# Token shift folded into doubled projections, a re-staged first recurrence, and high halves copied by ScalarE

**Profiler page.** One profiled execution on the slowest core, in us unless ns is written; L12 is line 12 of the kernel. 1 busy time (PEld: TensorE's weight loads), 2 busy tenths in 40 slices (PEclk: granted clock), 3 DMA queues, 4 the chain that ended last, 5 costly groups with the idle time before them and its releaser, 6 DMA issues.

```text
span 2178.3 us, 32383 instructions
## 1 busy us (share of the span) xinstructions
PE 1721.9 (79%) x11002; PEld 1285.1 (59%) x11002; DVE 1453.5 (67%) x2617; ACT 862.5 (40%) x1906; POOL 609.5 (28%) x591
## 2 busy tenths in 40 slices
PE   3673677889996799999999997895114999977874
PEld 1352365557673388887888884474112788745542
DVE  7996568499996565655565656798875422237886
ACT  2330017378883233332233330485221344334443
POOL 0132113233322354544445441231114300012111
PEclk8775789999997699999999998998556899988986
DMA  6000000000000234343333410000002000010000
GB/s 264 0 1 0 5 0 1 20 29 0 0 1 32 53 109 111 106 113 101 84 114 105 111 50 0 3 2 25 0 0 78 1 0 0 2 76 1 10 10 20
DMA packets 25962, 89.20 MB, mean 41 GB/s; under 512 B 5348, under 2 KB 5862, under 8 KB 23974
## 3 DMA queue, kind: packets, MB, share of 16 engines
q1 hardware_dynamic: 25894, 88.31, 13.5%
HBM read 85.16 MB, written 2.62 MB: 40 GB/s over the span
## 4 chain that ended last, share of the span: by engine, by line
PE 63%; DVE 19%; issue 9%; ACT 6%; POOL 3%; DVEq 0%; DMA 0%; POOLq 0%; ACTq 0%; SPq 0%
PE ps L1831 17%; PE ps L1844 8%; PE ps L324 5%; PE ps L1015 5%; PE ps L2150 4%; PE ps L2131 4%; PE ps L1046 3%; PE ps L1024 3%; ACT WORK L1188 2%; PE ps L1065 2%; DVE h L254 1%; PE ps L1422 1%; PE ps L675 1%; DVE stats L243 1%; PE ps L308 1%
## 5 line engine op out<-in xcount | busy, mean ns | idle before, releaser
L1831 PE MATMUL ps<-hT_all,moe_cut 128*128 x1536 | 381.9, 398 | 0.0
L1831 PEld LDWEIGHTS ps<-hT_all,moe_cut 128*128 128x128 f32 x1536 | 281.8, 189 | 62.2 <-issue 3.0
L1188 ACT ACTIVATE WORK<-WORK 128x64 f32<-128x64 f32 (+1 forms) x896 | 250.7, 363 | 18.1 <-DVE WORK L1103 18.0
L1868 POOL TENSOR_TENSOR moe_cut<-bits,ones 128x512 fp32r<-128x512 f32 (+1 forms) x128 | 138.6, 1082 | 286.7 <-PE ps L1844 197.3
L1844 PEld LDWEIGHTS ps<-moe_cut,moe_in_cut 128*128 128x128 f32 x1536 | 199.6, 188 | 14.0 <-DVE moe_in_cut L1725 2.9
L1844 PE MATMUL ps<-moe_cut,moe_in_cut 128*128 128x256 f32 x1536 | 202.6, 281 | 2.5 <-DVE moe_in_cut L1725 2.5
L1725 DVE TENSOR_TENSOR moe_in_cut<-WORK,moe_in_cut 128x512 fp32r<-128x512 f32 x128 | 143.7, 1122 | 87.9 <-ACT moe_in_cut L1763 87.9
L1015 PE MATMUL ps<-WORK 128*128 128x512 f32 x320 | 169.2, 615 | 11.5 <-POOL WORK L1234 8.9
L1718 DVE TENSOR_TENSOR WORK<-WORK 128x512 f32<-128x512 f32 x128 | 88.7, 693 | 129.4 <-ACT WORK L1761 129.4
L1763 ACT CAST moe_in_cut<-WORK 128x512 fp32r<-128x512 f32 x128 | 79.4, 621 | 204.8 <-DVE WORK L1722 204.8
L282 POOL TENSOR_TENSOR veps<-mv,epsilons 128x4 f32<-128x4 f32 x44 | 21.4, 487 | 493.3 <-DVE mv L247 493.0
(11 more groups left out here) (362 smaller groups left out, 3679.7 us busy)
## 6 DMA issues: line engine op xcount, KB each, us to landing
WORK<-moe_wT SPq DMA_DIRECT2D x128, 256.0 KB, 4.0
bits<-moe_weights SPq DMA_DIRECT2D x64, 384.0 KB, 4.3
WORK<-w_in SPq DMA_DIRECT2D x4, 1024.0 KB, 6.9
LATE<-w3f SPq DMA_DIRECT2D x1, 3072.0 KB, 13.0
ctx<-ctx_in SPq DMA_DIRECT2D x1, 2048.0 KB, 17.2
LATE<-f SPq DMA_DIRECT2D x1, 2048.0 KB, 22.4
ctxT<-ctxT_in SPq DMA_DIRECT2D x1, 2048.0 KB, 30.2
out<-x SPq DMA_DIRECT2D x4, 512.0 KB, 2.6
```

The source lines that it names most:

```text
L1188: ins = act.activation(row_of, row_of, ACT.Exp, bias=att_max[:, k % 4, a:a + 1])
L1831: ins = pe.matmul(ps[:, bank, :], cut[:, a, first:first + P], hT_parts[b][:, c, bass.ds(at, N)], start=(c == 0 and (a, b) == (0, 1)), stop ...
L1868: pool.tensor_tensor(high, moe_slot[n][:, part], ones[:, 0:1].to_broadcast([P, width]), ALU.mult)\
```

**Starting point.**

- median of 3 runs: 2176.74 us (2173.16 to 2176.82)
- profiled execution, its own time: 2180.07 us
- its span in the trace: 2178.3 us
- mean granted TensorE clock: 0.872 of full speed
- TensorE matmul busy: 1721.9 us (79%)
- VectorE busy: 1453.5 us (67%)
- ScalarE busy: 862.5 us (40%)
- GpSimd busy: 609.5 us (28%)

**Task.**

```python
def _L0_attn_ref(x, Wk, Wv, Wr, Wo, tm_k, tm_v, tm_r, time_decay, time_first, ln_g, ln_b):
    xx = shift(x)                       # the step before, zero at the first step
    k = (x * tm_k + xx * (1 - tm_k)) @ Wk.T
    v = (x * tm_v + xx * (1 - tm_v)) @ Wv.T
    r = sigmoid((x * tm_r + xx * (1 - tm_r)) @ Wr.T)
    y = layernorm(wkv(time_decay, time_first, k, v)) * ln_g + ln_b
    return (r * y) @ Wo.T
# wkv: the stabilised scan over steps, with a running maximum and two exponentials a step
# third sub-layer: x @ (sum of 8 factors / sqrt(8)); sixth: 64 experts, top 8 of them;
# ninth: 8 experts, 2 chosen from the sum of the router's logits over all rows
```

**Patch.**

- First sub-layer: the mixing leaves VectorE. ScalarE scales each of the weights Wk, Wv, Wr once by tm (in place) and once by 1 - tm (into a second buffer), and each projection is the sum of two products, of the turned group and of the same buffer one step earlier (rwkv_hT has a zero column before each sequence).
- First sub-layer: the output's normalisation, gate and output projection of group g - 1 move into the turn of group g, with statistics and a gate buffer of their own; the loops are unrolled. The values leave through the banks of the keys.
- The eight factors are summed by TensorE as products with the identity, behind the second sub-layer's matmuls, and scaled by ScalarE.
- Sixth and ninth sub-layers: ScalarE copies each turned group a second time from PSUM as the high half; GpSimd only subtracts.

```diff
+        rwkv_hT = LATE[:, GB * D:GB * D + SHIFTED_N].rearrange("p (c j t) -> p c j t", c=KC, j=GB)   # t is T + 1
+        rwkv_w_last = bits[:, :].bitcast(F32)[:, 0:3 * KC * D]
+        rwkv_r = [wkv_r, LATE[:, 3 * GB * D:4 * GB * D].rearrange("p (c j t) -> p c j t", c=KC, j=GB)]
...
         def rwkv_vector(dve, o):
-            layernorm_vector(dve, o, 0, 0)
-            shifted(0)
-            for n in range(3):
-                mixed(n)
-            group(0, first=True)
-            with dve.Fori(1, G - 1) as g:
-                group(g)
-            group(G - 1, last=True)
-            added(G - 1)
+            norm_vector(dve, o, 0, 0, x_of(0), lambda j: h[:, j, :], "h_ready")
+            for g in range(G):
+                last = g == G - 1
+                dve.wait_ge(S["rwkv_kvr"], g * 3 + 1)
+                wkv_peaks_vector(dve, o, wkv_two(wkv_k))
+                if g >= 2:
+                    added(g - 2)
+                wkv_args_vector(dve, o, wkv_two(wkv_k), "first0", False)
+                if not last:
+                    dve.wait_ge(S["hT_psum"], (turned(0) * G + g) * KC + KC)
+                    norm_stats_vector(dve, o, x_of(g + 1))
+                if g:
+                    out_stats_of(g - 1)
+                if not last:
+                    norm_apply_vector(dve, 0, g + 1, x_of(g + 1), lambda j: h[:, j, :], "h_ready")
+                wkv_den_vector(dve, o, g)
+                if g:
+                    out_normed(g - 1)
+                wkv_sums_vector(dve, o, wkv_two(wkv_v), v_ready=g * 3 + 2)
+                if g:
+                    gate_halved(g - 1)
+                wkv_numerator_vector(dve, o, g)
+                if g:
+                    gated(g - 1)
+                wkv_divide_vector(dve, o, g)
...
         def rwkv_scalar(act):
+            turned_in(0)
+            mix_weights()
+            keys_copied(0)
+            values_copied(0)
+            for g in range(G):
+                wkv_exp_scalar(act, g)
+                gate_tanh(g)
+                if g + 1 < G:
+                    turned_in(g + 1)
+                wkv_inverse_scalar(act, g)
+                if g + 1 < G:
+                    keys_copied(g + 1)
+                if g:
...                       # the affine copy of the normalised output of g - 1
+                if g + 1 < G:
+                    values_copied(g + 1)
...
             def projected(g, n):
-                pe.wait_ge(S["rwkv_mixed"], g * 3 + (n + 1))
+                now = part(W_A, W0, "kvr"[n])
+                last = rwkv_w_last[:, n * KC * D:(n + 1) * KC * D].rearrange("p (k n) -> p k n", k=KC)
                 for m in range(KC):
-                    ins = project(pe, (4, 2, 6)[n] + m, part(W_A, W0, "kvr"[n]), lambda c: flat(rwkv_mix["kvr"[n]][:, c]),
-                                  mc=m)
+                    to = ps[:, (4, 4, 6)[n] + m, :].rearrange("p (j t) -> p j t", j=GB)
+                    for c in range(KC):
+                        for i, w in enumerate((now, last)):
+                            ins = pe.matmul(to, w[:, c, m * P:(m + 1) * P], rwkv_hT[:, c, :, 1 - i:T + 1 - i],
+                                            start=(c == 0 and i == 0), stop=(c == KC - 1 and i == 1))
                 ins.then_inc(S["rwkv_kvr_psum"], 1)
...
+            for g in range(G):
+                last = g == G - 1
+                if not last:
+                    turn_tensor(pe, 0, g + 1)
+                    pe.wait_ge(S["hT_ready"], hT_count(0, g + 1))
+                    pe.wait_ge(S["rwkv_kvr"], g * 3 + 2)
+                    projected(g + 1, 0)
...
+                if g:
+                    normed(g - 1)
+                if not last:
+                    pe.wait_ge(S["rwkv_kvr"], (g + 1) * 3 + 1)
+                    projected(g + 1, 1)
...
+                if g:
+                    pe.wait_ge(S["rwkv_kvr"], g * 3 + 3)
+                    projected_out(g - 1)
                 wkv_tensor(pe, g)
+                if not last:
+                    if g:
+                        pe.wait_ge(S["x_done"], g * GB)
+                    else:
+                        pe.wait_ge(S["rwkv_kvr"], 3)
+                    projected(g + 1, 2)
...
         def ema_tensor(pe):
...
+            pe.wait_ge(S["f0_loaded"], 16)
+            pe.wait_ge(S["x_done"], B + GB)
+            for r in range(8):
+                ins = pe.matmul(ps[:, 0, :], ident, factor(r), start=(r == 0), stop=(r == 7))
+            ins.then_inc(S["factors_psum"], 1)
...
+        def high_scalar(act, g):
+            for c in range(KC):
+                act.copy(hT_parts[0][:, c, bass.ds(g * N, N)], ps[:, c, :]).then_inc(S["hT_high"], 1)
+
         def cut_hT(pool, o, s, g, ready):
-            pool.wait_ge(S["hT_ready"], hT_count(s, g))
+            pool.wait_ge(S["hT_high"], high_count(s, g))
             high, low = (m[:, :, bass.ds(g * N, N)] for m in hT_parts)
             whole = hT[:].rearrange("p c j t -> p c (j t)")
-            pool.tensor_tensor(high, whole, over(ones[:, 0:1].to_broadcast([P, N]), 1, KC), ALU.mult).then_inc(o.sem, o.one())
-            pool.wait_ge(o.sem, o.now())
             pool.tensor_tensor(low, whole, high, ALU.subtract).then_inc(S[ready], 1)
```

More of the change, by code:

```diff
@@ L260, in norm_vector @@
             norm_apply_vector(dve, s, g, src, dst, ready, nth)
-        NORMS = [2, 2, 1, 1, 1, 1, 1, 1, 1, 1, 1, 1]
+        NORMS = [1, 2, 1, 1, 1, 1, 1, 1, 1, 1, 1, 1]
         def norms(s, g, nth=0):
[L267 to L271, removed]
             return G * sum(NORMS[:s]) + g * NORMS[s] + (nth + 1)
@@ L355, in decoder @@
         wkv_dec = take(KC)
-        more("wkv_args", "wkv_ratio_arg", "wkv_den", "wkv_log", "wkv_inverse", "wkv_exp", "wkv_ready", "wkv_psum", "wkv_setup")
+        more("wkv_v_used", "wkv_args", "wkv_ratio_arg", "wkv_den", "wkv_log", "wkv_inverse", "wkv_exp", "wkv_ready", "wkv_psum", "wkv_setup")
         def wkv_setup_vector(dve, o, s, decay):
@@ L385, in wkv_setup_scalar, with wkv_two, wkv_peaks_vector, wkv_args_vector @@
             act.activation(wkv_dec[:, 0:KC], wkv_dec[:, 0:KC], ACT.Exp).then_inc(S["wkv_setup"], 1)
[L387 to L394, removed]
+        def wkv_two(t):
+            return t.rearrange("p c j t -> p c (j t)")
+        def wkv_peaks_vector(dve, o, k):
             dve.tensor_tensor_scan(flat(wkv_pp), flat(wkv_w), k.rearrange("p c n -> p (c n)"), NO_MAX,
                                           ALU.add, ALU.max).then_inc(o.sem, o.one())
+        def wkv_args_vector(dve, o, k, first, in_factor):
+            eight = lambda t: t.rearrange("p c j t -> p (c j) t")
+            prev, pp, f1, f2, ratio = (wkv_two(t) for t in (wkv_prev, wkv_pp, wkv_f1, wkv_f2, wkv_e2))
             dve.wait_ge(o.sem, o.now())
@@ L428, in wkv_vector, with wkv_numerator_vector, wkv_divide_vector @@
                 .then_inc(o.sem, o.one())
-            if next_norm:
-                next_norm()
+        def wkv_numerator_vector(dve, o, n):
+            ratio = wkv_two(wkv_e2)
+            dve.wait_ge(S["wkv_v_used"], n + 1)
             dve.wait_ge(o.sem, o.now())
             dve.tensor_tensor(ratio, ratio, wkv_before(wkv_aa), ALU.add).then_inc(o.sem, o.one())
+        def wkv_divide_vector(dve, o, n):
+            q, ratio, root = (wkv_two(t) for t in (wkv_q, wkv_e2, wkv_e1))
             dve.wait_ge(S["wkv_inverse"], n + 1)
@@ L465, in wkv_tensor @@
             ins.then_inc(S["wkv_psum"], 1)
-        rwkv_mix = {name: LATE[:, (n + 1) * GB * D:(n + 2) * GB * D].rearrange("p (c j t) -> p c j t", c=KC, j=GB)
-                    for n, name in enumerate("kvr")}
-        rwkv_diff = wkv_f1
+        SHIFTED_N = KC * GB * (T + 1)
+        rwkv_hT = LATE[:, GB * D:GB * D + SHIFTED_N].rearrange("p (c j t) -> p c j t", c=KC, j=GB)
+        rwkv_w_last = bits[:, :].bitcast(F32)[:, 0:3 * KC * D]
         rwkv_normed = LATE[:, 0:GB * D].rearrange("p (j d) -> p j d", j=GB)
-        mix_less1 = st2[:, 0:3 * KC]
-        more("rwkv_mixed", "rwkv_kvr_psum", "rwkv_kvr", "rwkv_n", "rwkv_n_psum", "rwkv_ln", "rwkv_gated", "rwkv_out")
+        rwkv_r = [wkv_r, LATE[:, 3 * GB * D:4 * GB * D].rearrange("p (c j t) -> p c j t", c=KC, j=GB)]
+        rwkv_ln = wkv_pp
+        mix_rest = st2[:, 0:3 * KC]
+        out_stats = LATE[:, GB * D + SHIFTED_N:GB * D + SHIFTED_N + GB * 6].rearrange("p (j n) -> p j n", j=GB)
+        OUT_MV = GB * D + SHIFTED_N + GB * 6
+        out_mv = LATE[:, OUT_MV:OUT_MV + GB * 2].rearrange("p (j n) -> p j n", j=GB)
+        out_veps = LATE[:, OUT_MV + GB * 2:OUT_MV + GB * 3]
+        out_rstd = LATE[:, OUT_MV + GB * 3:OUT_MV + GB * 4]
+        more("rwkv_mix_ready", "rwkv_kvr_psum", "rwkv_kvr", "rwkv_n", "rwkv_n_psum", "rwkv_ln", "rwkv_gated", "rwkv_out",
+             "rwkv_out_stats", "rwkv_out_rstd")
         def rwkv_vector(dve, o):
@@ L478, in rwkv_vector, with x_of, wkv_out @@
             a, b = COLS["tm_k"][0], COLS["tm_r"][1]
-            dve.tensor_scalar(mix_less1, cols[:, a:b], -1.0, None, ALU.add).then_inc(o.sem, o.one())
```

(193 more changed lines are left out.)

57 lines of the change are left out of this document (29 added, 28 removed).

**Outcome.** Change in run time: -1.0%.

The kernel after takes 2153.11 us (2151.39 to 2157.27, 4 runs) against 2176.78 us before (2173.16 to 2183.07, 4 runs): a ratio of 0.9896, 95% interval 0.9875 to 0.9916. It is about 23 us faster, where 8 us slower was forecast.

The account below looks back on a forecast made before the run. The prediction took the first sub-layer to turn from VectorE-bound to TensorE-bound, adding 19 us, with 10 us back in the expert fronts: 2177 + 19 - 10 = 2186 us, leaning to 2185 us, range 2168 to 2199 us.

Parts of the forecast that it names:

- VectorE sets the pace before: First recurrence stage before the change: VectorE busy 37.48 of 40 us, TensorE 26.15 us, one group taking 37.3 us.
- The price of the added matmul instructions: First sub-layer's doubled projections: 24 more matmul instructions a group at 0.61 us each, 14.6 us of TensorE time.
- The same step, as a sum: First sub-layer: TensorE's work per group was to go from about 24.4 us to 39 us.
- The stage turns TensorE-bound: First sub-layer: bound moves from VectorE to TensorE, with 40 or 41 us per group including the wait for turned activations.
- The start costs 4 us, the end 5 us more: First sub-layer: scaled weights and longer key projection cost about 4 us, the last group's outstanding normalisation about 5 us.
- +10: First sub-layer: three periods between groups were to cost 3 x 3.3 = 10 us more.
- The fronts of the two expert sub-layers give 10 us: Sixth and ninth sub-layers: GpSimd loses a 1.91 us copy per group, returning about 1.9 us in each of three turns.
- The factors' sum on TensorE is worth nothing: Sum of the eight factors: moves to idle TensorE time, with no gain expected.
- The strongest way to the other side: First sub-layer: deeper pipeline, period near 34 us, TensorE at full clock, stage gains some 8 us, 2160 us; faster: chance 0.28.

**Why the prediction was wrong.**

It forecast 2185 us with a range of 2168 to 2199 us; the time is 2153.11 us. The main cause of the gain is that in the first sub-layer two parts work together. Folding the token shift into doubled projections takes 6 us of mixing a group off VectorE, and the order that puts a group's output a turn later lets TensorE fill its idle time with them. The sub-layer ended 15.3 us earlier in the trace (169.0 against 184.3 us). In the old order the folding gained nothing: the sub-layer ended 6 us later than before and the kernel took as long as before (ratio 1.0005). In the new order, with all else the same, it was worth 7.6 us: with the mixing left on VectorE the sub-layer ended at 176.6 us, and VectorE was busy for 39.55 of 40 us. The times agree: 0.9954 against 0.9896 is 12.6 us. A smaller part, about 5 of the 15.3 us by an estimate, is the sum of the eight factors that left GpSimd; the point on it below has the rows. Taken over the whole time, the change with the high halves put back on GpSimd has a ratio of 0.9936, 14 us less than before (interval 9 to 19 us), and ScalarE's copies of the high halves bring the other 8.7 us.

Point by point:

- **VectorE sets the pace before.** Right: it was busy for 37.48 of 40 us, and with the folding alone for 31.57 us. That alone made no turn shorter (37.9 us against 37.3 us), because waits for the doubled key projection took the place.
- **The price of the added matmul instructions, 0.61 us each, 14.6 us a group.** This is the step that failed, by its size. It divided the busy time of 96 instructions (58.4 us) by their number. But that busy time was taken at a mean granted clock of 0.79, between the levels of 1.2 and 2.4 GHz (0.5 and 1.0). At a granted clock of 1.00, 16 instructions in a row take 7.15 us, 0.45 us each, so the 24 added ones are worth 10.7 us a group and not 14.6 us. More than that, the added work itself keeps the clock up, so the old instructions became cheaper as well. The three projections of one group took 5.96, 3.60 and 5.29 us before, and the doubled ones 7.15, 7.13 and 6.88 us: 6.3 us more a group, 0.26 us for each added instruction. The eight transposes of the recurrence took 428 ns each before and 272 ns after. With the products over the shifted columns left out the clock fell from 1.00 to 0.76, and the sub-layer ended only 8.2 us earlier, though 96 instructions were gone.
- **The same step, as a sum.** TensorE's 39 us a group put an old 24.4 us, measured at the lower clock, and a new 14.6 us on top of each other. The measured windows have TensorE busy for 22.9 us in the 25.2 us of the first full turn and 27.7 us in the 31.4 us of the second.
- **The stage turns TensorE-bound.** Right in kind, in the first turns: from 48 to 92 us the chain of waits consists of projections and short copies. The forecast period of 40 to 41 us was wrong. The scans start at 32.1, 57.2, 88.0 and 119.6 us, periods of 25.1, 30.8 and 31.6 us, where before they started at 28.3, 64.3, 101.5 and 141.5 us.
- **The start costs 4 us, the end 5 us more.** Right: the first scan starts 32.1 - 28.3 = 3.8 us later. From the last scan to the last addition it is 49.4 us against 42.8 us, 6.6 us more. With the three periods, 87.5 us against 113.2 us, this gives 3.8 - 25.7 + 6.6 = -15.3 us, the measured difference. The forecast had +10 in place of -25.7 us.
- **The fronts of the two expert sub-layers give 10 us.** Right in mechanism and nearly in size: with the high halves made by GpSimd again the ratio was 0.9936 against 0.9896, 8.7 us. Twelve normalising operations that ran beside GpSimd's work took 14.9 us before and 10.2 us after in each front, 4.7 us less in three turns. The trace has 3.1 us in the sixth front and about 6 us in the ninth.
- **The factors' sum on TensorE is worth nothing.** This term was put at nothing without a look at what GpSimd's sum did to VectorE. Before, GpSimd summed from 132.80 to 147.76 us, and seven VectorE operations beside it took 13.5 us that took 7.5 us in other turns: the recurrence's first scan 3.35 us instead of 2.28 us, a product 2.28 us instead of 1.23 us. The last of the three periods was 2.7 us longer than the one before it, and three of the operations, behind it, took 2.4 us longer, so an estimate is 5 us. No kernel moved the sum alone.
- **The strongest way to the other side.** It named the mechanism, a deeper pipeline with TensorE at full clock, and gave 2160 us at a period near 34 us. The gain was larger still, with periods of 25.1 to 31.6 us. Its side had a chance of 0.28, because it was weighed against a sum that already carried the wrong price.

The Trainium skill, page "TensorE: Matmul & The Clock Gate", section "Wait — 56ns, not 53.3ns?", has back-to-back matmuls of 512 columns start 426.7 ns apart at 1.2 GHz and 215.7 ns apart at 2.4 GHz, and its page "FP8 and Floating Point Precision", section "TensorE Precision Notes", gives a true fp32 product four passes. An estimate from the two pages, with the two instructions that the traces show for each product taking two passes each, is 16 x 2 x 0.2157 = 6.9 us. The trace agrees closely, with 7.15 us.

Of the fronts the trace shows first that four normalising operations took 4.98 us beside GpSimd's copy and subtraction, and 1.27 us without. The Trainium skill, page "GPSIMD Engine Reference", section "1. Specifications", says that GpSimd's interfaces to SBUF are shared with VectorE. By that rule the moved copy gives VectorE's time back, and the trace agrees: 14.9 us fell to 10.2 us.

**What to carry to other kernels.**

Price added matmuls by a row of back-to-back instructions at the full granted clock, not by a busy time taken at a middling clock. Then ask whether the added work raises the clock for what was there already: here 24 added instructions a group cost 6.3 us of TensorE's time, where 14.6 us had been forecast. When work moves from a bound engine to one with gaps, look at whether the order of the loop lets the two overlap. The same folding gained nothing in the old order, made the sub-layer 20 us longer when the key projection alone was moved ahead, and paid (7.6 us) when the output was put off by a group. Look, too, at what else runs beside a bound engine: work that leaves GpSimd can shorten VectorE's operations.

**What the runs showed of the hardware.**

The same code of the first sub-layer ended at 169.0 us in the whole change and at 172.8 us in the kernel with the high halves on GpSimd again, which differs from it only in later sub-layers. The chain of the second has, in the third turn, a key projection that takes 10.21 us, at a granted clock of 0.70, and the value projection after it at 1.00:

```profile
103.46 10.21 PE ps L673 x16
...
114.76 7.13 PE ps L673 x16
```

TensorE had waited for VectorE and ScalarE before the first of them in both kernels, and in the whole change's trace that projection took 7.15 us, at a granted clock of 1.00. So up to 4 us of such a stage's time are not fixed by its code, and a difference of that size between two traces is not a finding. The same holds for the third sub-layer with the mixing on VectorE (0.66 for 0.89, 3.3 us) and for the ninth's loop with the folding alone (5 us).

VectorE's operations took longer while GpSimd worked on arrays in SBUF. Beside the factors' sum a product over 128x1024 took 2.28 us instead of 1.23 us and a scan 3.35 us instead of 2.28 us; beside the high copy and the subtraction four normalising operations took 4.98 us instead of 1.27 us.
